# Column-major y in a fused scan-and-FFN kernel: ScalarE evicts, VectorE turns, the DMAs sort, and the tile loop is written out

### What is the reference?

```python
xn  = layernorm(x)                                  # x: (16, 1024, 256) f32, no affine part
# branch 1, a gated linear recurrence over t
t   = (einsum(xn, W_U) * W_V).sum(-1) + xn @ W_toP  # (.., 128)
lam = sigmoid(sigmoid(xn @ W_F) @ W_lam)            # (.., 64)
s   = scan(s = lam*s + t @ B_mat)                   # (.., 64), along t
h1  = (t + s @ C_mat) @ W_fromP                     # (.., 256)
# branch 2, ternary weights with one scale per output row, and a low-rank term
h   = bitlinear(xn, w_fc) + gate * (xn @ v.T @ fast_b.T @ u.T)   # (.., 1024)
h2  = bitlinear(relu(h)**2, w_proj)                 # (.., 256)
out = x + h1 + h2
```

### What does the change do?

y is made with its 256 columns on the partitions (two banks of 128 columns by 512 tokens), with the weights as the stationary side. ScalarE scales each bank out of PSUM, VectorE transposes it in 32x32 blocks, adds a residual laid out in the same way, and four stores of 32 partitions put each block where it belongs. The column order of w_proj and W_fromP is permuted at load for this. The residual is loaded in that layout too. Rows of both transfers in DRAM are 64 floats (256 B); they were 256 floats. The hardware loop is replaced by 32 written-out tiles.

```diff
-    x_t = x.rearrange("b t d -> (b t) d").rearrange("(n c p) d -> n p c d", c=CH, p=P)
+    TB = TOK // 32
+    x_b = x.rearrange("b t d -> (b t) d").rearrange("(n t s) (b f) -> n b s t f", t=TB, s=32, b=4)
-    out_t = out.rearrange("b t d -> (b t) d").rearrange("(n c p) d -> n p c d", c=CH, p=P)
+    out_b = out.rearrange("b t d -> (b t) d").rearrange("(n t s) (b f) -> n b s t f", t=TB, s=32, b=4)
...
-        xres = sb("xres", [P, 2, CH, D])
+        xres = sb("xres", [P, 2, TB, 64])
-        y_sb = sb("y_sb", [P, CH, D])
-        obuf = sb("obuf", [P, 2, CH, D])
+        yT = sb("yT", [P, KD, TOK])
+        yblk = sb("yblk", [P, TB, KD, 32])
+        obuf = sb("obuf", [P, 2, TB, 64])
...
-        def run_tiles(eng, tile_steps):
-            for i in range(UNROLL):
+        def run_tiles(tile_steps):
+            for i in range(NT):
                 tile_steps(i, i)
-            with eng.Fori(1, NT // UNROLL - 1) as turn:
-                for k in range(UNROLL):
-                    tile_steps(turn * UNROLL + k, k)
-            for k in range(UNROLL):
-                tile_steps(NT - UNROLL + k, k)
... SyncE
+            def load_res(i, slot):
+                for b in range(4):
+                    src = x_b[i, b] if isinstance(i, int) else x_b[bass.ds(i, 1), b].rearrange("n s t f -> s (n t) f")
+                    sp.dma_start(xres[32 * b:32 * b + 32, slot, :, :], src).then_inc(res_loaded[slot], 16)
...
                     sp.wait_ge(added, at(i, 2, 0))
-                    sp.dma_start(out_t[bass.ds(i - 1, 1)].rearrange("n p c d -> p (n c) d"),
-                                 obuf[:, (k - 1) % 2, :, :]).then_inc(stored[(k - 1) % 2], 16)
+                    for b in range(4):
+                        to = out_b[i - 1, b] if isinstance(i, int) else (
+                            out_b[bass.ds(i - 1, 1), b].rearrange("n s t f -> s (n t) f"))
+                        sp.dma_start(to, obuf[32 * b:32 * b + 32, (k - 1) % 2, :, :]).then_inc(stored[(k - 1) % 2], 16)
                     if not is_tile(i, NT - 1):
-                        sp.dma_start(xres[:, (k + 1) % 2, :, :],
-                                     x_t[bass.ds(i + 1, 1)].rearrange("n p c d -> p (n c) d")
-                                     ).then_inc(res_loaded[(k + 1) % 2], 16)
+                        load_res(i + 1, (k + 1) % 2)
... ScalarE, called in step h == 2 of the next tile, ahead of its relu
+            def y_scaled(i, g):
+                act.wait_ge(q_used, at(i, H, H))
+                act.wait_ge(yblk_done, at(i, KD, 0))
+                act.activation(yT[:, g, :], y_bank[g][:, :], ACT.Copy, scale=s2[:, g:g + 1]).then_inc(y_done, 1)
... VectorE: y_scaled (step h == 1) goes, turn_y and add_residual are called in step h == 2
-            def y_scaled(i):
...
+            def turn_y(i):
+                for g in range(KD):
+                    dve.wait_ge(y_done, at(i, KD, g + 1))
+                    dve.wait_ge(added, at(i, 2, 0))
+                    dve.transpose(yblk[:, :, g, :], yT[:, g, :].rearrange("p (t s) -> p t s", s=32)).then_inc(yblk_done, 1)
+
+            def add_residual(i, k):
+                dve.wait_ge(res_loaded[k % 2], ring_dma(i, k % 2, 2, PUTS))
+                dve.wait_ge(stored[k % 2], at(i, PUTS // 2, -(PUTS // 2) * (k % 2)))
+                dve.wait_ge(yblk_done, at(i, KD, KD))
                 for j in range(2):
...
+                    ts = slice(j * TB // 2, (j + 1) * TB // 2)
+                    dve.tensor_tensor(obuf[:, k % 2, ts, :], yblk[:, ts, :, :].rearrange("p t k r -> p t (k r)"),
+                                      xres[:, k % 2, ts, :], ALU.add).then_inc(added, 1)
... TensorE
             def from_product(i):
                 pe.wait_ge(tl_done, at(i, 1, 1))
-                for c in range(CH):
-                    pe.wait_ge(y_done, at(i, 2, c // 2 - 1))
...
+                for g in range(KD):
+                    pe.wait_ge(y_done, at(i, KD, g + 1 - KD))
+                    split3(y_bank[g][:, :], [(wfrom_h[:, g * P:(g + 1) * P], wfrom_l[:, g * P:(g + 1) * P],
+                                              t_h[:, :], t_l[:, :])], True, False)
...
             def project(i, h):
                 pe.wait_ge(ql_done, at(i, H, h + 1))
-                for c in range(CH):
-                    dst = y_bank[c // 2][:, (c % 2) * D:(c % 2 + 1) * D]
+                for g in range(KD):
                     for m in (q_h, q_l):
-                        ins = pe.matmul(dst, m[:, h % QR, c * P:(c + 1) * P], tern2[:, h, :], start=False,
-                                        stop=(h == H - 1 and m is q_l), skip_group_check=True)
+                        ins = pe.matmul(y_bank[g][:, :], tern2[:, h, g * P:(g + 1) * P], m[:, h % QR, :],
+                                        start=False, stop=(h == H - 1 and m is q_l))
                 ins.then_inc(q_used, 1)
```

More of the change, by code:

```diff
@@ L39 @@
 CH = TOK // P
-UNROLL = 4
 LAG = 2
@@ L72, in build @@
     H = HID // P
-    assert (KD, H, CH, TPS) == (2, 8, 4, 2) and PR == 64 and 4 * R == P - PR and NT % UNROLL == 0
-    x_t = x.rearrange("b t d -> (b t) d").rearrange("(n c p) d -> n p c d", c=CH, p=P)
+    assert (KD, H, CH, TPS) == (2, 8, 4, 2) and PR == 64 and 4 * R == P - PR
+    TB = TOK // 32
+    x_b = x.rearrange("b t d -> (b t) d").rearrange("(n t s) (b f) -> n b s t f", t=TB, s=32, b=4)
     x_n = x.rearrange("b t d -> (b t) d").rearrange("(n a c s) d -> n a s c d", a=4, c=CH, s=32)
-    out_t = out.rearrange("b t d -> (b t) d").rearrange("(n c p) d -> n p c d", c=CH, p=P)
+    out_b = out.rearrange("b t d -> (b t) d").rearrange("(n t s) (b f) -> n b s t f", t=TB, s=32, b=4)
     turned = nc.dram_tensor("turned", [2 * KD * 4, 32, 4, P], F32, kind="Internal").ap()
@@ L255, in build @@
         y_done = sem("y_done")
+        yblk_done = sem("yblk_done")
         added = sem("added")
@@ L328, in _ @@
             load(cc_nat[PR:P, :], C_mat, "mat")
-            load(wpj_nat[:, :, :], w_proj.rearrange("(g p) h -> p g h", p=P), "proj")
-            load(wfrom_nat[:, :], W_fromP, "from")
+            for b in range(4):
+                load(wpj_nat[32 * b:32 * b + 32, :, :],
+                     w_proj.rearrange("(b g r) h -> b r g h", b=4, g=KD)[b], "proj")
+            for g in range(KD):
+                load(wfrom_nat[:, g * P:(g + 1) * P].rearrange("p (b r) -> p b r", b=4),
+                     W_fromP.rearrange("p (b g r) -> g p b r", b=4, g=KD)[g], "from")
             load_x(1, 1)
+            def load_res(i, slot):
+                for b in range(4):
+                    src = x_b[i, b] if isinstance(i, int) else x_b[bass.ds(i, 1), b].rearrange("n s t f -> s (n t) f")
+                    sp.dma_start(xres[32 * b:32 * b + 32, slot, :, :], src).then_inc(res_loaded[slot], 16)
             for n in range(2):
-                sp.dma_start(xres[:, n, :, :], x_t[n]).then_inc(res_loaded[n], 16)
+                load_res(n, n)
             def place_x(i, k):
@@ L361, in tile_steps @@
                 load_x(i + 4, k % 2)
-            run_tiles(sp, tile_steps)
+            run_tiles(tile_steps)
             for j in range(2):
                 sp.wait_ge(added, 2 * NT - 1 + j)
-                cs = slice(2 * j, 2 * j + 2)
-                sp.dma_start(out_t[NT - 1][:, cs, :], obuf[:, (NT - 1) % 2, cs, :]
-                             ).then_inc(stored[(NT - 1) % 2], 16)
+                ts = slice(j * TB // 2, (j + 1) * TB // 2)
+                for b in range(4):
+                    sp.dma_start(out_b[NT - 1, b][:, ts, :], obuf[32 * b:32 * b + 32, (NT - 1) % 2, ts, :]
+                                 ).then_inc(stored[(NT - 1) % 2], 16)
             for n in range(2):
-                sp.wait_ge(stored[n], 16 * (NT // 2 + (n == (NT - 1) % 2)))
+                sp.wait_ge(stored[n], PUTS * (NT // 2 + (n == (NT - 1) % 2)))
         @block.gpsimd
@@ L435, in tile_steps @@
                     moments_of(i + 2)
-            run_tiles(pool, tile_steps)
+            run_tiles(tile_steps)
         @block.scalar
@@ L533, in _ @@
             act.activation(uz_h[:, :, :], uz_nat[:, :, :], ACT.Copy).then_inc(uz_h_done, 1)
-            act.wait_ge(w_loaded["proj"], 16)
+            act.wait_ge(w_loaded["proj"], 16 * 4)
             act.wait_ge(abs1_done, H)
@@ L566, in tile_steps @@
                         xT_high(i + 1, k + 1)
+                    if h == 2 and not first:
+                        y_scaled(i - 1, 0)
+                    if h == 2 and not first:
+                        y_scaled(i - 1, 1)
                     if h == 5 and not last:
@@ L579, in tile_steps @@
                         z_high(i + 1, k + 1)
-            run_tiles(act, tile_steps)
+            run_tiles(tile_steps)
+            for g in range(KD):
+                y_scaled(NT - 1, g)
         @block.vector
@@ L682, in split_q @@
                                   ALU.subtract).then_inc(ql_done, 1)
-            def y_scaled(i):
-                dve.wait_ge(q_used, at(i, H, H))
```

(19 more changed lines are left out.)

### What did one profiled run look like?

The page is one execution under the profiler, slowest core; times in us unless marked ns, Lnnn a source line. Parts: engine busy times, 40 slices in busy tenths (PEclk is TensorE's granted clock), DMA queues, the critical chain, the costliest instruction groups (busy, mean ns, idle before and its releaser), DMA issues.

```text
span 809.8 us, 15704 instructions
## 1 busy us (share of the span) xinstructions
PE 771.3 (95%) x4512; PEld 675.3 (83%) x4512; DVE 618.1 (76%) x1134; ACT 568.9 (70%) x968; POOL 222.8 (28%) x721
## 2 busy tenths in 40 slices
PE   2889999999989999899998999989998999999996
PEld 2678888888878888788887888878887888888885
DVE  4778878878777878687886787687877787787763
ACT  3557876777776777587776778767777777777774
POOL 4243222233312233322223322133331323333000
PEclk9999999999999999999999999999999999999999
DMA  9104444333434433345432434434343443433211
GB/s 257 47 26 105 104 131 131 105 105 105 124 86 130 116 91 109 90 113 130 130 106 79 128 95 113 130 97 111 104 124 84 130 129 93 113 108 88 69 53 53
DMA packets 97208, 85.87 MB, mean 106 GB/s; under 512 B 7153, under 2 KB 88833, under 8 KB 97153
## 3 DMA queue, kind: packets, MB, share of 16 engines
q1 hardware_dynamic: 95232, 84.76, 38.9%
q10 hardware_dynamic: 1920, 0.54, 0.3%
HBM read 52.77 MB, written 32.51 MB: 105 GB/s over the span
## 4 chain that ended last, share of the span: by engine, by line
PE 86%; issue 6%; DVE 5%; POOL 1%; ACT 1%; DVEq 0%; ACTq 0%; SPq 0%
PE bank L912 27%; PE bank L904 26%; PE bank L839 16%; PE bank L905 7%; PE bank L893 6%; PE bank L874 1%; DVE s_seq L664 1%; PE bank L873 1%; DVE stats L598 1%; PE bank L883 1%; PE bank L884 1%; DVE xT_l L639 1%; DVE q_l L681 1%; ACT r_buf L497 1%; PE bank L962 0%
## 5 line engine op out<-in xcount | busy, mean ns | idle before, releaser
L497 ACT ACTIVATE r_buf<-bank,s 128x512 f32<-128x512 f32 x256 | 174.6, 682 | 150.3 <-PE bank L905 145.2
L912 PE MATMUL bank<-tern,q_h 128*128 128x256 f32 x1024 | 251.9, 281 | 0.9 <-DVE q_l L681 0.9
L912 PE MATMUL bank<-tern,q_l 128*128 128x256 f32 x1024 | 250.6, 279 | 0.0
L681 DVE TENSOR_TENSOR q_l<-q_buf,q_h 128x512 fp32r<-128x512 f32 x256 | 173.1, 687 | 47.2 <-ACT q_h L506 43.5
L904 PE MATMUL bank<-xT_h,tern 128*128 128x512 f32 x512 | 202.0, 395 | 0.4 <-ACT low_st L549 0.4
L912 PEld LDWEIGHTS bank<-tern,q_h 128*128 128x128 f32 x1024 | 192.7, 188 | 11.4 <-DVE q_l L681 1.1
L904 PE MATMUL bank<-xT_l,tern 128*128 128x512 f32 x512 | 202.1, 395 | 0.0
L912 PEld LDWEIGHTS bank<-tern,q_l 128*128 128x128 f32 x1024 | 192.3, 188 | 9.9
L503 ACT ACTIVATE q_buf<-r_buf 128x512 f32<-128x512 f32 x256 | 162.0, 633 | 12.0
L402 POOL TENSOR_TENSOR mean<-stats 128x4 f32<-128x4 f32 x32 | 8.9, 278 | 411.5 <-DVE stats L598 405.0
L904 PEld LDWEIGHTS bank<-xT_h,tern 128*128 128x128 f32 x512 | 96.2, 188 | 14.1 <-ACT low_st L549 0.8
(11 more groups left out here) (140 smaller groups left out, 1210.9 us busy)
## 6 DMA issues: line engine op xcount, KB each, us to landing
xbuf<-L_attn_x SPq DMA_DIRECT2D x128, 128.0 KB, 4.0
xres<-L_attn_x SPq DMA_DIRECT2D x32, 512.0 KB, 4.6
out<-obuf SPq DMA_DIRECT2D x31, 512.0 KB, 3.2
turned<-xblk SPq DMA_DIRECT2D x120, 128.0 KB, 2.5
xT<-turned SPq DMA_DIRECT2D x30, 512.0 KB, 4.4
wfc_nat<-L_ffn_w_fc SPq DMA_DIRECT2D x1, 1024.0 KB, 10.2
wpj_nat<-L_ffn_w_proj SPq DMA_DIRECT2D x1, 1024.0 KB, 10.1
wu_nat<-L_attn_W_U SPq DMA_DIRECT2D x1, 512.0 KB, 6.8
```

The source lines that it names most:

```text
L497: act.activation(r_buf[:, h % 2, :], p_bank[h % 2][:, :], ACT.Relu, scale=s1[:, h:h + 1]).then_inc(r_done, 1)
L681: dve.tensor_tensor(q_l[:, h % QR, :], q_buf[:, h % QR, :], q_h[:, h % QR, :], ALU.subtract).then_inc(ql_done, 1)
L912: ins = pe.matmul(dst, m[:, h % QR, c * P:(c + 1) * P], tern2[:, h, :], start=False, stop=(h == H - 1 and m is q_l), skip_group_check=True)
```

### How long did it take before?

| | before |
|---|---|
| profiled execution: time, span | 811.62 us, 809.8 us |
| busy: PE / DVE / ACT / POOL | 95% / 76% / 70% / 28% |
| granted TensorE clock | 0.995 |
| chain of waits: PE, issue, DVE | 86%, 6%, 5% |
| one `project` (8 matmuls of 256 columns) in the chain | 0.94 us |
| six matmuls of 512 columns in the chain (t product) | 1.40 us |
| VectorE L598 waiting on "issue" | 22.7 us in 5 waits |
| TensorE L839 waiting for xT_l | 10.9 us in 5 waits |
| VectorE y_scaled L687 / add L698, one 128x512 | 681 ns / 683 ns |
| VectorE block transpose L625, 128x1024 | 1242 ns |
| ScalarE r_buf L497 (scaled eviction, 128x512) | 682 ns |
| ScalarE idle before L497, waiting for TensorE | 145.2 us |
| xT transfer, issue to landing | 4.4 us |
| all DMA queues: packets, MB | 97208, 85.87 MB |

### Did it help?

Run time went down by 1.2%.

| kernel | median, us | runs | ratio to before, 95% interval |
|---|---|---|---|
| before | 812.18 | 4 | |
| after (the full change) | 802.04 (800.11 to 803.16) | 4 | 0.9884 [0.9854, 0.9915] |

A forecast was written before the change was run, and what follows sets the result against it. TensorE was taken to bound the kernel; 811.9 - 12 (turns) - 2 (matmuls) + 1.5 (end) = 799 us, and with 1 us of DMA stalls the forecast was 800 us, range 793 to 836.

The forecast's parts named there:

- the turns: Five hardware-loop turns, where VectorE makes xT_l late for TensorE: 2.36 us each; writing the loop out removes about 12 us.
- the matmuls: Matmuls in each tile, four of 512 columns for eight of 256: about 0.06 us a tile, 2 us in all.
- the end: End of the kernel: the chain of eviction, transpose, add and store gets about 1.5 us longer.
- stalls behind the DMA queue: 256 B packets at about 30 ns delay xT by perhaps 2 us: small stalls in part of the tiles, 1 us in sum.
- in issue: VectorE at a turn of the hardware loop: loses 4.79 us, so xT_l comes late.
- the rival: DMA queue: 256 B packets cost 40 ns, TensorE stalls 1.7 us in 30 tiles, about 850 us; chance of slower 0.22.
- some 0.7 us: Slack given to TensorE against late xT, beyond the 1.7 us free before xT is read.

### Why was the prediction right, and where its terms were off?

The time was forecast at 800 us and measured at 802.04 us, ratio 0.9884 [0.9854, 0.9915]. The main cause is the one forecast, the end of VectorE's loop turns: with the loop written out on VectorE alone and everything else as before, the kernel took 798.29 us (0.9833 [0.9804, 0.9861]), the same as with it written out on all five engines (797.81). The total is in part luck. The forecast added -12 us for the turns, -2 for the matmuls, +1.5 for the end and +1 for stalls behind the DMA queue; the traces show -13.7, 0, +3.7 and 0. Each of the four was off by 1 to 2.2 us, and the errors nearly cancelled.

**The turns: 12 us forecast, 13.7 found.** One turn was measured at 2.36 us and taken five times. Four cost 2.36 to 2.56. The first cost 4.03, some 1.6 us more than the length of its gap explains, because the granted clock was 0.66 on average over the 5 us after it. One turn stood for all five.

**Why a turn costs anything.** The forecast had VectorE losing 4.79 us "in issue" and did not say on what. It is the fetch of the loop's own code. VectorE stood still for 4.5 to 4.7 us at each turn, and two instruction packets of 8 KB came in that time, the later one starting 2.9 us before VectorE's first operation and taking 1.0 us; what fills the rest of the gap no view shows. With VectorE looping over two tiles instead of four, half the code and eleven jumps back instead of five, the gaps were gone, 27 of the 42 packets on that queue as well, and the kernel took 799.05 us with a loop still in it. Why VectorE's loop was fetched again at each turn and ScalarE's, nearly as long (271 recorded instructions a turn against 294), was not, stays open. The Trainium skill, "Runtime: NRT & Kernel Launch", section "Instruction fetch mechanics", says that a taken branch to a target outside the engine's small instruction window forces a DMA fetch before execution goes on; the packets in the gaps agree. It gives refills in blocks of 16 KiB; the packets here were 8 KB (0.34 MB in 42).

**From VectorE's gap to TensorE.** After the gap VectorE makes xT_l late, the low part of the turned input that the next tile's gate product needs. A gap cost TensorE its length less 2.1 us: 4.48 us cost 2.36, 4.00 us cost 1.89 (with six instructions added ahead of the loop), 2.91 us cost 0.79 (new layout, loop kept). Those 2.1 us are the slack in a tile without a turn, as in this line of the timeline before:

```profile
405.48 1.29 DVE L639 TENSOR_TENSOR xT_l<-xT,xT_h 128x512 fp32r<-128x512 f32 x2 [1.55 <-ACT xT_h L467]
```

VectorE waits 1.55 us there for ScalarE, and TensorE's gate product starts 1.9 us after xT_l is begun, where 1.3 us are enough after a turn. These 0.6 us are the "some 0.7 us" that the forecast gave TensorE without a row.

**The wider matmuls: 2 us forecast, nothing found.** The forecast took eight matmuls of 256 columns at 0.94 us against four of 512 at 0.93 and multiplied a hundredth of a microsecond by 256. Both kernels repeat a tile in 23.33 us. A difference in the last digit of a printed row is not a term.

**The end: 1.5 us forecast, 3.7 found.** The forecast counted the longer chain of eviction, transpose, add and store; of it 0.96 us came, up to the first store. It did not count that the last tile's stores became eight issues on one queue, 3.85 us instead of 0.98, and that the last W_fromP product waits 0.53 us for the evictions with no gate product to cover it; 0.9 us came back between the last issue and the end of the span. With the loop written out and the old layout kept the kernel took 797.81 us: the layout part of the change costs about 4 us and returns nothing. Half of the last stores issued from ScalarE's queue shortened the end by 1.2 us in the trace; by time (801.42 us) that could not be told from the full change.

**The DMA queue: 1 us of stalls forecast, none found; the rival was 850 us if 256 B packets cost 40 ns.** They cost 21 ns, less than the 30 ns that the forecast extrapolated from packets of 1 KB and 512 B. Those two sizes belong to different transfers, the 512 B packets to the write of the turned xn alone (39 ns each), so together they were no measure of what size alone costs. The packets of store and residual load ran for 5.9 us, where the forecast had 8 and the rival 10.2, and xT was issued 6.2 us ahead of its reader, as before (6.1).

**The layout with the loop kept was faster than before (805.79 us).** That is not a gain of the layout per tile, which stayed at 23.33 us, but a shorter gap at its turns, 2.9 us instead of 4.5. Six instructions added ahead of VectorE's loop in the kernel before moved the gap to 3.8 and 4.0 us in four of the five turns (809.23 us), but half or more of that came from a jump that ended earlier, and from the jump to VectorE's next instruction it was still 4.5 to 4.7 us (4.8 to 5.0 before). With the new layout that was 3.3 to 3.8 us; why is open.

### What carries over to other kernels?

In a hardware loop look at every engine for idle time put down to "issue" at the turn, and at the instruction queues for packets in it: an engine whose loop code is refetched stands still (here for 2.6 to 5.6 us), and only what exceeds its slack reaches the engine that bounds the kernel. Halving that one engine's loop body was worth about as much here as writing the whole program out (799.05 us against 797.81). When a change bundles several parts, price its last tile by itself, store issues included: what every tile hides, the last one shows.

### What did the runs show of the hardware that was not expected?

- VectorE's gap at a jump back differed between kernels: 4.5 to 4.7 us in the kernel before, 3.8 and 4.0 us (once 5.57) with six small instructions ahead, 2.6 to 3.2 us in the kernel with the new layout and the loop, none with the loop halved. One or two 8 KB packets came in it.
- ScalarE, GpSimd, SyncE and TensorE turned the same loops without a gap that reached the chain; with VectorE written out alone TensorE kept its 23.33 us through all of them. ScalarE's loop of 288 recorded instructions jumped back without a packet in the layout kernel; VectorE's of 294 in the kernel before drew two.
- One gap of 2.22 us on TensorE was followed by 5 us at a mean granted clock of 0.66; gaps of 2.11 to 2.31 us at the four later turns were not. With six instructions added ahead of VectorE's loop it was the third turn, after a gap of 3.21 us on TensorE (0.66 again), and not the other four (1.42 to 1.63 us).
- A packet of 256 B took 21 ns, one of 512 B about 40 ns and one of 1 KB 54 ns, in stretches whose DMA share was 0.86, 0.51 and 0.77. The first and the last are the same residual load and store in the two kernels, the middle one is the write of the turned xn, so the three are not one price by size.
